# Expert tiles of 256 rows in place of 384, with two of eight low weight parts moved from GpSimd to VectorE

### What is the reference?

```python
rh = gelu(x @ rW1 + rb1); probs = softmax(rh @ rW2 + rb2)
expert_weights, expert_indices = top_k(probs, 2)        # 3200 (token, expert) pairs
for e in range(4):                                      # We1: 256 x 1024, We2: 1024 x 256
    xi = x * token_mask[..., e:e + 1]
    h = gelu(xi @ We1[e] + be1[e])
    yo = h @ We2[e] + be2[e]
    out = out + yo * combine_w[..., e:e + 1]
```

### What was edited?

In the second layer a tile holds 256 rows (2 sub-tiles of 128) instead of 384, and the bound for the number of tiles goes from 12 to 16; the number of rows computed goes from 4608 to 4096. Each tile still loads 2 MB of weights and splits them. Of the 8 low parts of a tile's weights VectorE computes pieces 5 and 7 (`SHARE`), GpSimd the other six; every wait on low parts is split over two semaphores. The thresholds that count full tiles per expert go from 5 to 7. The first layer's stage keeps its tiles, and `SHARE` is empty there.

```diff
-ROWS1, SUB1 = 128, 3
+ROWS1, SUB1 = 128, 2
 TILE1 = ROWS1 * SUB1
 TILES1 = (2 * S * B + E1 * (TILE1 - 1)) // TILE1
+FULLS1 = S * B // TILE1 + 1
...
+        SHARE = [5, 7] if second else []
+        REST = [k for k in range(FC) if k not in SHARE]
...
+        def shared(b, n):
+            return len(SHARE) * (b.s + 2) + n
+        def rest(b, n):
+            return len(REST) * (b.s + 2) + n
+        def wait_low(eng, b, k):
+            n = len([x for x in REST if x <= k])
+            eng.wait_ge(g_w, rest(b, n))
+            n = len([x for x in SHARE if x <= k])
+            if n:
+                eng.wait_ge(d_lo, shared(b, n))
...
             def load_w(b):
-                sp.wait_ge(g_w, upto(b, TWO_BEFORE))
+                sp.wait_ge(g_w, rest(b, -len(REST)))
+                if SHARE:
+                    sp.wait_ge(d_lo, shared(b, -len(SHARE)))
                 sp.dma_start(raw[:, b.u, :], weights[expert(b)]).then_inc(ld_w[b.u], 16)
...
                 pool.wait_ge(ld_w[b.u], b.loaded)
                 pool.wait_ge(s_y, upto(b, TWO_BEFORE))
-                for k in range(FC):
+                for k in REST:
                     c = piece(k)
                     pool.wait_ge(a_w, upto(b, k))
                     pool.tensor_tensor(w_lo[:, b.u, c], raw[:, b.u, c], w_hi[:, b.u, c].bitcast(F32),
...
+            def low(k):
+                def stage(b):
+                    if not b.looped and b.s == 0:
+                        return
+                    dve.wait_ge(a_w, upto(b, k))
+                    dve.wait_ge(s_y, upto(b, TWO_BEFORE))
+                    dve.tensor_tensor(w_lo[:, b.u, piece(k)], raw[:, b.u, piece(k)],
+                                      w_hi[:, b.u, piece(k)].bitcast(F32), ALU.subtract).then_inc(d_lo, 1)
+                return stage
...
             for f in range(FC):
                 stages += [(split_h(f), 0)] + ([(out, -1)] if f == 2 else []) + ([(split_x, 1)] if f == 5 else [])
+                if SHARE and f == 1:
+                    stages += [(low(SHARE[1]), 0)]
+                if SHARE and f == 7:
+                    stages += [(low(SHARE[0]), 1)]
...
-                        pe.wait_ge(g_w, upto(b, 1 if f == 0 else 3))
+                        wait_low(pe, b, 1 if f == 0 else 3)
...
-                        pe.wait_ge(g_w, upto(b, 4 + f // 2))
+                        wait_low(pe, b, 4 + f // 2)
```

More of the change, by code:

```diff
@@ L879, in route @@
         gone = sb("gone", [P, 2, S])
-        full = sb("full", [P, E, 5])
+        full = sb("full", [P, E, FULLS1])
         upto = [sb("upto0", [P, PADE + E]), sb("upto1", [P, PADE + E])]
@@ L948, in _ @@
             if second:
-                link(dve.tensor_tensor(full[A], by8(run[at][A, PAD + S - 1, :], [B, E, 5]),
-                                       keep.view("thresholds")[A].unsqueeze(1).to_broadcast([B, E, 5]), ALU.is_gt))
+                link(dve.tensor_tensor(full[A], by8(run[at][A, PAD + S - 1, :], [B, E, FULLS1]),
+                                       keep.view("thresholds")[A].unsqueeze(1).to_broadcast([B, E, FULLS1]),
+                                       ALU.is_gt))
                 link(dve.tensor_reduce(upto[0][A, PADE:PADE + E], full[A], AX.X, ALU.add))
@@ L1052, in expert_tiles @@
         d_xh, d_x, d_hh, d_h, d_y = dve_sems = [sem(n) for n in ("x_hi_r", "x_r", "h_hi_r", "h_r", "ys_r")]
-        g_w, d_w = sem("w_lo_r"), sem("w_lo_first")
+        g_w, d_w, d_lo = sem("w_lo_r"), sem("w_lo_first"), sem("w_lo_shared")
         block = ctx.enter_context(nc.Block())
@@ L1115, in _ @@
         def _(pool):
-            pool.sem_inc(g_w, 2 * FC)
+            pool.sem_inc(g_w, 2 * len(REST))
             for j in range(2):
@@ L1157, in stage @@
                         act.wait_ge(s_y, upto(b, TWO_BEFORE))
-                        act.wait_ge(g_w, upto(b, TWO_BEFORE))
+                        act.wait_ge(g_w, rest(b, -len(REST)))
+                        if SHARE:
+                            act.wait_ge(d_lo, shared(b, -len(SHARE)))
                     c = piece(k)
@@ L1195, in _ @@
             dve.sem_inc(d_h, 2 * FC)
+            if SHARE:
+                dve.sem_inc(d_lo, 2 * len(SHARE))
             for k in range(FC):
@@ L1201, in _ @@
                                   ALU.subtract).then_inc(d_w, 1)
+            if SHARE:
+                dve.wait_ge(d_w, FC)
+                dve.sem_inc(d_lo, len(SHARE))
+            def low(k):
[7 more added lines that the diff above has]
+                return stage
             def split_x(b):
@@ L1743 @@
                   ("bq", DC), ("bk", DC), ("bv", DC), ("ln1w", DC), ("ln1b", DC), ("ln2w", DC),
-                  ("ln2b", DC), ("rb1", RH // P), ("fills", 16), ("thresholds", 5), ("eps", 1),
+                  ("ln2b", DC), ("rb1", RH // P), ("fills", 16), ("thresholds", FULLS1), ("eps", 1),
                   ("router", DC * E0), ("rW2", (RH // P) * E1)):
@@ L1772, in laid_out @@
     put("fills", np.broadcast_to(np.arange(16), (P, 16)))
-    put("thresholds", np.broadcast_to(TILE1 * np.arange(5), (P, 5)))
+    put("thresholds", np.broadcast_to(TILE1 * np.arange(FULLS1), (P, FULLS1)))
     for name, v in (("bq", L0["bq"]), ("bk", L0["bk"]), ("bv", L0["bv"]), ("ln1w", F0["ln1_weight"]),
```

### What does the profiler show before the change?

One profiled execution on the slowest core, in us unless ns is written; L12 is line 12 of the kernel. 1 busy time (PEld: TensorE's weight loads), 2 busy tenths in 40 slices (PEclk: granted clock), 3 DMA queues, 4 the chain that ended last, 5 costly groups with the idle time before them and its releaser, 6 DMA issues. The chain is left out here.

```text
span 1089.2 us, 17720 instructions
## 1 busy us (share of the span) xinstructions
PE 772.8 (71%) x5028; PEld 653.0 (60%) x5028; DVE 582.9 (54%) x1445; ACT 381.5 (35%) x937; POOL 506.7 (47%) x575
## 2 busy tenths in 40 slices
PE   5638998398830099999982888791049999999900
PEld 4427887234520089999971667571049999999800
DVE  0626996296751055656642666204117777676623
ACT  1314554144511044444410344330125555554300
POOL 5213442253527345665604675102736565666266
PEclk9768998555865599999995999895569999999955
DMA  5373330400023534333003665002363444533033
GB/s 168 115 276 117 114 103 22 44 0 1 0 89 94 149 105 168 142 131 125 19 26 118 183 194 176 27 2 64 113 228 113 171 162 138 195 118 122 16 95 101
DMA packets 80339, 118.25 MB, mean 109 GB/s; under 512 B 22384, under 2 KB 68587, under 8 KB 77739
## 3 DMA queue, kind: packets, MB, share of 16 engines
q1 hardware_dynamic: 70487, 103.31, 29.5%
q0 software_dynamic: 8192, 12.84, 4.2%
q10 hardware_dynamic: 1620, 1.64, 0.5%
HBM read 91.40 MB, written 26.64 MB: 108 GB/s over the span
## 5 line engine op out<-in xcount | busy, mean ns | idle before, releaser
L1136 POOL TENSOR_TENSOR f_w_lo<-f_raw,f_w_hi 128x512 fp32r<-128x512 f32 x144 | 222.6, 1557 | 177.0 <-ACT f_w_hi L1160 177.0
L1215 DVE CAST f_h_hi<-f_g 128x384 fp32r<-128x384 f32 (+1 forms) x160 | 89.0, 556 | 129.0 <-ACT f_g L1181 128.9
L1287 PE MATMUL f_ps_y<-f_w_hi,f_h_hi 128*128 128x256 f32 (+1 forms) x544 | 153.7, 283 | 4.3 <-DVE f_h_lo L1217 4.3
L1287 PE MATMUL f_ps_y<-f_w_lo,f_h_hi 128*128 128x256 f32 (+1 forms) x544 | 153.1, 281 | 0.0
L1287 PE MATMUL f_ps_y<-f_w_hi,f_h_lo 128*128 128x256 f32 (+1 forms) x544 | 152.9, 281 | 0.0
L1217 DVE TENSOR_TENSOR f_h_lo<-f_g,f_h_hi 128x384 fp32r<-128x384 f32 (+1 forms) x160 | 125.2, 782 | 5.5
L1269 PE MATMUL f_ps_h<-f_x_hi,f_w_hi 128*128 128x384 f32 (+1 forms) x320 | 119.2, 372 | 10.7 <-DVE f_x_lo L1208 10.1
L1269 PE MATMUL f_ps_h<-f_x_lo,f_w_hi 128*128 128x384 f32 (+1 forms) x320 | 115.5, 361 | 0.0
L1269 PE MATMUL f_ps_h<-f_x_hi,f_w_lo 128*128 128x384 f32 (+1 forms) x320 | 115.5, 361 | 0.0
L1287 PEld LDWEIGHTS f_ps_y<-f_w_hi,f_h_hi 128*128 128x128 f32 (+1 forms) x544 | 101.6, 187 | 10.1 <-POOL f_w_lo L1136 4.5
L1287 PEld LDWEIGHTS f_ps_y<-f_w_lo,f_h_hi 128*128 128x128 f32 (+1 forms) x544 | 101.8, 187 | 2.6
(11 more groups left out here) (228 smaller groups left out, 1569.5 us busy)
## 6 DMA issues: line engine op xcount, KB each, us to landing
f_raw<-in_w_f SPq DMA_DIRECT2D x20, 2048.0 KB
ctxT<-in_ctxT SPq DMA_DIRECT2D x16, 361.0 KB, 3.1
e_ctxT<-in_ctxT SPq DMA_DIRECT2D x16, 361.0 KB, 4.3
slots<-zeros SPq DMA_DIRECT2D x1, 4608.0 KB
f_xs<-slots SPq DMA_DIRECT2D x12, 384.0 KB
outs<-f_ys SPq DMA_DIRECT2D x12, 384.0 KB
ctxN<-in_ctx SPq DMA_DIRECT2D x16, 256.0 KB
e_ctxN<-in_ctx SPq DMA_DIRECT2D x16, 256.0 KB
```

Source lines behind the costliest of these rows:

```text
L1136: pool.tensor_tensor(w_lo[:, b.u, c], raw[:, b.u, c], w_hi[:, b.u, c].bitcast(F32), ALU.subtract).then_inc(g_w, 1)
L1215: dve.tensor_copy(h_hi[:, f % RING, :], g[:, f % 2, :]).then_inc(d_hh, 1)
L1287: mm = pe.matmul(ps_y[b.u][0:R, m * D:(m + 1) * D], l, r, start=(f == 0 and k == 0 and m % 2 == 0), stop=(f == FC - 1 and k == 2), skip_gr ...
```

### How long did it take before?

| | |
|---|---|
| time, median of 3 (lowest to highest) | 1090.5 us (1086.85 to 1090.54) |
| the profiled execution: its span | 1089.2 us |
| TensorE matmul (PE) busy | 772.8 us, 71% |
| TensorE weight load (PEld) busy | 653.0 us, 60% |
| VectorE (DVE) busy | 582.9 us, 54% |
| ScalarE (ACT) busy | 381.5 us, 35% |
| GpSimd (POOL) busy | 506.7 us, 47% |
| second layer's expert stage | from about 800 to 1035 us of the span |

### What happened to the run time?

Run time went up by 0.63%.

| | before | after |
|---|---|---|
| median of 20 runs (lowest to highest) | 1086.6 us (1082.1 to 1091.6) | 1093.9 us (1088.9 to 1099.8) |
| ratio, 95% interval | | 1.0063 (1.0045 to 1.0082) |

The change made the kernel slower by 0.63%, about 7 us. The time lies inside the stated range, but on the other side of the old one: 1081 us was forecast.

The account below looks back on a forecast made before the run. The prediction took TensorE as the bound before; after, VectorE at 12.3 us beside TensorE at 12.0 us, overlapping imperfectly, gave 13.4 us per tile. That saved 9 us, smaller loads and stores perhaps 1 us more: 1081 us, range 1066 to 1104 us.

Parts of the forecast that it names:

- TensorE's part: sixteen tiles of 12.0 us, 30 us less: Second layer's expert stage: 96 matmuls and 4 transposes take 12.0 us per 256-row tile, sixteen 192 us, about 30 us less.
- VectorE's 12.3 us per tile: Second layer's expert stage: VectorE's 8.9 us scaled by columns, plus 2.1 us for two low parts and 1.3 us given back.
- 13.4 us per tile, two full engines that overlap imperfectly: Expert stage: VectorE and TensorE, coupled twice per chunk, take 13.4 us per tile, 214 us for sixteen, 9 us less.
- The strongest way to the other side: Expert stage: VectorE and GpSimd take turns, 15 us per tile, sixteen 240 us, ending at 1107 us; slower had chance 0.26.
- The two low parts on VectorE as a cost of 2.1 us: Expert stage: two low parts of 512 columns come to VectorE and add 2.1 us per tile, from h_lo's mean of 782 ns.
- TensorE as the bound of the kernel before: Second layer's expert stage: TensorE bounds, busy 38.47 of 40 us; 126 instructions per tile, 18.6 us, twelve tiles 223 us.

### Why was the prediction wrong?

The main cause: VectorE is held up while GpSimd subtracts a low part, and this cost does not shrink with the rows of a tile. It is paid per tile of 2 MB weights, and the change made 16 tiles out of 12. With GpSimd's parts cut to an eighth, and the bias loads that then came to the front issued earlier, the changed kernel took 1052.2 us, 42 us less than the 1093.9 us that it takes, and TensorE ran without a pause at 12.0 us per tile; earlier bias loads alone left it at 1093.1 us.

- *TensorE's part: sixteen tiles of 12.0 us, 30 us less.* Right, and not what bounds. Freed of VectorE's standstill, with GpSimd's parts cut to an eighth and the biases early, the changed kernel ran 333 to 335 instructions in 40 us, 12.0 us per tile of 100. In the changed kernel itself a tile takes 14.5 us, with VectorE busy 37 to 38 of 40 us.
- *VectorE's 12.3 us per tile.* This is the step that failed: VectorE was busy 13.7 us per tile. The forecast had 4.0 us of waiting for GpSimd in the 12.3 us: 0.22 us, the difference between the mean and the quiet duration of h_lo (the low part of the hidden activations), on 18 instructions, kept whole although the tile shrank. For the kernel before that is about right. By the means with GpSimd's parts whole and cut to an eighth, all eight on GpSimd at 384 rows, the waiting is 8 x (801 - 558) ns for h_lo, 8 x (543 - 376) ns for the cast and once 1928 - 959 ns for the low part of the rows: 4.2 us per tile. But it did not stay so. In the changed kernel it is 8 x (811 - 425) ns for h_lo, 8 x (579 - 291) ns for the cast and 2 x (885 - 749) ns for VectorE's own low parts: 5.7 us per tile, with six parts on GpSimd in place of eight. VectorE, now busy nearly all the time, meets GpSimd more often: in the timelines from 850 to 1000 us it is held 5.0 times per tile before (16 of 64 subtractions h_lo, 16 of 64 casts, all 8 splits of the rows) and 6.2 times after (32 of 82, 28 of 82, and 4 of 20 low parts). A mean over quiet and held instructions, 0.22 us each, hid a price of about 1 us for each that is held, 1.40 us in place of 0.42 us, and so hid that the number of meetings decides.
- *13.4 us per tile, two full engines that overlap imperfectly.* 1.1 us too little; sixteen times that is 18 us. The allowance itself, 1.1 us above VectorE's time, was about right (14.5 us against 13.7 us); what was missing was in VectorE's time. The strongest way to the other side was told as engines that take turns, at 15 us per tile. The timeline shows this wherever the two meet: while GpSimd runs its parts of 1.38 us, VectorE completes one cast or subtraction per part. It came out at 14.5 us.
- *The two low parts on VectorE as a cost of 2.1 us.* The sign of the share as a whole was wrong. Putting the two parts back on GpSimd at 256 rows made the kernel slower, 1116.2 us against 1093.9 us; moving them to VectorE at 384 rows made it faster, 1071.1 us, 0.9845 (0.9825 to 0.9864) of the kernel before. On VectorE a part takes 0.69 us when GpSimd rests; on GpSimd it takes 1.4 us, and can hold a VectorE instruction for about 1 us of that.
- *TensorE as the bound of the kernel before.* Nearly. It was 96% busy, yet a tile of 18.6 us had 1.2 us of pauses: without them (384 rows, GpSimd's parts cut to an eighth, 1073.7 us) it runs 287 to 290 instructions in 40 us where it ran 271. Busy matmuls overlap, so the busy share shows less than what the pauses cost; the count per window shows it.

Thus the change is two with opposite signs: the share of low parts is worth 16 us at 384 rows and 22 us at 256 rows (without it the stage also began at a lower granted clock, 0.83 in one profiled execution, which is part of the 22 us), and the smaller tile costs 29 us without the share and 23 us with it. The measured 7 us are what is left.

The Trainium skill, "SBUF — State Buffer", section "SBUF: two separate sides", says that VectorE and GpSimd share one pair of SBUF ports as an exclusive lock: a VectorE instruction in a two-port mode, or with two SBUF inputs against a GpSimd instruction that reads SBUF, or a GpSimd instruction, whichever starts first, holds it to its end, and the other one blocks. The traces agree: beside GpSimd's parts of 1.38 us a held cast or subtraction lasts 1.37 to 1.40 us, where alone the one takes 0.29 us and the other 0.42 us, and the eviction, whose main input is in PSUM, takes 682 ns in the mean beside whole parts and 683 ns beside parts cut to an eighth. That the ports are the mechanism is the page's statement; the runs show who holds whom and for how long.

### What carries over to other kernels?

Before a tile is made smaller, list the work that is done per tile whatever its rows are, with the engines that it holds up as well as those it occupies; here that was GpSimd's split of 2 MB of weights. Where VectorE and GpSimd both work out of SBUF, look at the timeline for VectorE instructions that last as long as GpSimd's beside them: a part taken off GpSimd can be worth more to VectorE than the part costs it. And when an edit that removes a wait brings less than its sum, look for the next wait in line before giving up the theory: here the late biases were worth nothing alone and 28 us once VectorE was free.

### What was not expected of the hardware?

A short pause of TensorE had an aftermath. In the run with GpSimd's parts cut to an eighth TensorE was busy 0.22 of 2 us at a wait for biases, and the granted clock was 0.57 to 0.58 over the next 4 us, near the lower of its two levels (1.2 GHz), with 12 instructions in 2 us where full speed gives 19. And small loads were late behind large ones: in that run the biases (132 KB), issued after a 2 MB weight load, made ScalarE wait up to 3.5 us, and the larger of their two loads landed 6.8 us after its issue (median); issued ahead of the weights it landed after 3.0 us, and ScalarE did not wait for it at all.
